# Waiting for the high part first in split-operand matmuls of a two-layer graph network, with f1 and f2 in separate calls and all engines reordered

**Trace summary.** The page is one execution under the profiler, slowest core; times in us unless marked ns, Lnnn a source line. Parts: engine busy times, 40 slices in busy tenths (PEclk is TensorE's granted clock), DMA queues, the critical chain, the costliest instruction groups (busy, mean ns, idle before and its releaser), DMA issues.

```text
span 190.5 us, 3772 instructions; the slowest of 8 cores (189.8 to 190.5 us)
## 1 busy us (share of the span) xinstructions
PE 179.5 (94%) x1272; PEld 165.0 (87%) x1272; DVE 146.7 (77%) x382; ACT 134.5 (71%) x284; POOL 109.6 (58%) x151
## 2 busy tenths in 40 slices
PE   3989989989999999999999999999879999999994
PEld 3869869968998998998988989999769988799794
DVE  2789889999658796675797688489985997899443
ACT  3439959989999999968987949862699266623310
POOL 4502499525277959568755396589376486635200
DMA  6999100484004340300000000300000000000113
GB/s 135 240 268 351 60 0 0 98 243 134 3 0 110 89 108 30 110 0 3 0 0 0 3 0 0 112 3 2 0 0 3 0 0 3 0 0 3 57 55 110
DMA packets 5474, 11.13 MB, mean 58 GB/s; under 512 B 968, under 2 KB 2896, under 8 KB 5328
## 3 DMA queue, kind: packets, MB, share of 16 engines
q1 hardware_dynamic: 5456, 10.90, 19.8%
HBM read 9.85 MB, written 1.05 MB: 57 GB/s over the span
## 4 chain that ended last, share of the span: by engine, by line
PE 67%; DVE 10%; DMA 6%; ACT 6%; POOL 3%; issue 3%; SPq 3%; ACTq 0%; DVEq 0%; POOLq 0%
PE banks L437 19%; PE banks L439 18%; PE banks L438 18%; DMA xb<-x 6%; PE banks L592 6%; PE banks L603 2%; DVE q L1298 2%; ACT p L932 2%; DVE stats L1250 2%; DVE pT_lo L1343 1%; POOL rstd L1757 1%; SPq L375 1%; DVE xb L1418 1%; DVE h_lo L1431 1%; ACT p L911 1%
## 5 line engine op out<-in xcount | busy, mean ns | idle before, releaser
L1343 DVE TENSOR_TENSOR pT_lo<-banks,pT_hi 128x512 fp32r<-128x512 f32 x40 | 26.2, 684 | 7.7 <-ACT pT_hi L854 7.2
L932 ACT ACTIVATE p<-p,nm 128x512 f32<-128x512 f32 x40 | 28.5, 724 | 0.0
L1298 DVE CUSTOM_DVE_ANT_0 q<-mask,banks,some 128x512 f32<-128x512 bf16 x36 | 25.0, 743 | 4.3 <-PE banks L556 2.2
L1736 POOL TENSOR_TENSOR h_lo<-yb,h_hi 128x512 fp32r<-128x512 f32 x14 | 18.0, 1298 | 14.5 <-ACT h_hi L854 14.5
L854 ACT ACTIVATE pT_hi<-banks 128x512 fp32r<-128x512 f32 x40 | 22.2, 596 | 5.5 <-PE banks L603 2.8
L1731 POOL TENSOR_SCALAR yb<-yb 128x512 f32<-128x512 f32 x20 | 13.0, 655 | 15.9 <-ACT yb L961 15.9
L437 PE MATMUL banks<-pT_hi,Wh_hi 128*128 128x256 f32 (+1 forms) x56 | 18.9, 338 | 0.0
L437 PE MATMUL banks<-Wo_hi,h_hi 128*128 128x256 f32 x64 | 18.4, 288 | 0.0
L439 PE MATMUL banks<-pT_hi,Wh_lo 128*128 128x256 f32 (+1 forms) x56 | 18.4, 329 | 0.0
L438 PE MATMUL banks<-pT_lo,Wh_hi 128*128 128x256 f32 (+1 forms) x56 | 18.4, 329 | 0.0
L439 PE MATMUL banks<-Wo_hi,h_lo 128*128 128x256 f32 x64 | 18.1, 282 | 0.0
(11 more groups left out here) (214 smaller groups left out, 623.5 us busy)
## 6 DMA issues: line engine op xcount, KB each, us to landing
p<-adj SPq DMA_DIRECT2D x2, 512.0 KB, 7.6
xb<-x SPq DMA_DIRECT2D x2, 512.0 KB, 10.1
p<-L_gnn_W_out SPq DMA_DIRECT2D x1, 1024.0 KB, 14.0
turned_heads<-W_heads_turned SPq DMA_DIRECT2D x1, 768.0 KB, 11.2
xa<-x SPq DMA_DIRECT2D x2, 256.0 KB, 2.8
y<-L_gnn_W_heads SPq DMA_DIRECT2D x2, 256.0 KB, 7.0
yb<-L_gnn_W_heads SPq DMA_DIRECT2D x2, 256.0 KB, 11.0
xa<-adj_turned SPq DMA_DIRECT2D x1, 512.0 KB, 5.3
```

The source lines that it names most:

```text
L932: nc.scalar.activation(p[:, t, :], p[:, t, :], ACT.Exp, bias=nm[:, n % 2, t:t + 1], accum_out=rsum[:, t:t + 1]).then_inc(unit_exp, 1)
L1298: nc.vector.tensor_tensor_reduce(out=q[:, t, :], in0=mask[:, t, :], in1=psum("row", n)[:, :], scale=some[:, t:t + 1] if n else 1.0, scalar ...
L1343: tt(lo, bank, f32(probs(n, 0, jt)[0]), ALU.subtract).then_inc(probs_lo, 1)
L1736: tt(lo, part, f32(hi), ALU.subtract).then_inc(elu_lo_made, 1)
```

**Timings so far.**

| | value |
|---|---|
| median of 3 runs | 192.84 us (192.61 to 192.95) |
| profiled execution's own time | 192.62 us |
| its span, slowest core (core 2) | 190.5 us (cores: 189.8 to 190.5) |
| granted TensorE clock | 1.000 on all eight cores |
| busy, PE / PEld / DVE / ACT / POOL | 94% / 87% / 77% / 71% / 58% of the span |
| chain that ended last | PE 67%, DVE 10%, DMA 6%, ACT 6%, POOL 3%, issue 3% |

**Task.**

```python
def reference(x, adj, ...):          # x: 16 x 512 x 256, adj: 512 x 512, int32
    def gat_heads(x, adj, W, a):     # W: H x F x O, a: H x 2O
        Wh = jnp.einsum('bnf,hfo->bhno', x, W)
        f1 = jnp.einsum('bhno,ho->bhn', Wh, a[:, :O])
        f2 = jnp.einsum('bhno,ho->bhn', Wh, a[:, O:])
        e = f1[:, :, :, None] + f2[:, :, None, :]
        e = jnp.where(e > 0, e, 0.01 * e)
        e = jnp.where(adj[None, None] > 0, e, -1e9)
        attn = jax.nn.softmax(e, axis=-1)
        return jnp.einsum('bhnm,bhmo->bhno', attn, Wh)

    # layer 0: four heads, then one output head, then a small feed-forward net
    h = relu(layernorm(x))
    g = elu(gat_heads(h, adj, W_heads, a_heads))             # 4 heads of 256
    g = transpose(g, (0, 2, 1, 3)).reshape(B, N, -1)
    out = elu(gat_heads(g, adj, W_out[None], a_out[None])[:, 0])
    y = relu(out @ w1 + b1) @ w2 + b2 + out
    x = x + layernorm(y) * ln_gamma + ln_beta
    # layer 1: messages
    h = relu(layernorm(x))
    mi, mj = h @ Wi.T, h @ Wj.T
    return x + deg * (mi + b) + adj @ mj
```

**Modification.**

`split3` is no longer used for most products. All matmuls that read the hi part of the late operand run first, after a wait on that hi part; those that read its lo part form a second loop after a second wait. This is done in `project_first`, `attention`, `half_attention`, `out_project`, `ffn_up`, `ffn_down`, `messages` and `gather`; the number of matmuls stays the same. `out_scalars` takes a third argument, so that f1 and f2 of a half are separate calls, and its consumers wait for each by its own count. The lists of all engines are reordered.

```diff
             def ffn_up(b, half):
 ...
+                pe.wait_ge(elu_hi_made, KC * unit(OUT, b) + half + 1)
+                for dt in range(KC):
+                    for k in range(KC):
+                        for i in range(2):
+                            mm(to[:, cols(dt, N // 2)], F1[i][:, k, cols(dt)], oh[0][:, k, cols(half, N // 2)],
+                               start=dt == 0 and k == 0 and i == 0, stop=False, skip_group_check=True)
                 pe.wait_ge(elu_lo_made, KC * unit(OUT, b) + half + 1)
                 for dt in range(KC):
                     for k in range(KC):
-                        last = split3(to[:, cols(dt, N // 2)], cut(F1, ALL, k, cols(dt)), cut(oh, ALL, k, cols(half, N // 2)),
-                                      dt == 0 and k == 0, k == KC - 1)
+                        last = mm(to[:, cols(dt, N // 2)], F1[0][:, k, cols(dt)], oh[1][:, k, cols(half, N // 2)],
+                                  start=False, stop=k == KC - 1, skip_group_check=True)
                 last.then_inc(up_psum, 1)
 ...
-            def out_scalars(b, half):
+            def out_scalars(b, half, j):
 ...
-                for j, done in ((1, f2_made), (0, f1_made)):
-                    for t in (2 * half, 2 * half + 1):
 ...
+                last.then_inc(f2_made if j else f1_made, 1)
 ...                                    # the list of PE, start
             project_first(1)
+            idle_first(4)
             weigh(1)
 ...
             weigh(3)
+            idle_attention(3)
             half_transposes(0, 0)
             feature_rows(0)
             project(0, 2, 0)
+            spread(1)
             feature_columns(0)
-            spread(1)
+            project(0, 2, 1)
             half_transposes(0, 1)
-            project(0, 2, 1)
+            idle_attention(3)
             half_attention(0, 0)
             spread(2)
-            idle_first(3)
             make_hT(1)
+            project(0, 3, 0)
             half_attention(0, 1)
-            project(0, 3, 0)
             transposes(1, 0)
             spread(3)
+            idle_between(3)
             transposes(1, 1)
 ...                                    # the list of PE, output heads
             out_project(1, 2)
             half_transposes(8, 0)
+            out_project(1, 3)
             half_transposes(8, 1)
-            out_project(1, 3)
+            spread(9)
             half_attention(8, 0)
-            spread(9)
             half_attention(8, 1)
+            half_transposes(9, 0)
             ffn_up(0, 0)
-            idle_output(4)
-            half_transposes(9, 0)
             ffn_up(0, 1)
 ...                                    # the list of DVE, output heads
             prob_lo(8, 0)
             prob_lo(8, 1)
+            out_scalars(1, 0, 1)
+            out_scalars(1, 1, 1)
+            out_scalars(1, 0, 0)
+            masked(9, 0)
+            out_scalars(1, 1, 0)
+            maximum(9, 0)
             prob_lo(8, 2)
-            out_scalars(1, 0)
-            out_scalars(1, 1)
             prob_lo(8, 3)
-            masked(9, 0)
+            masked(9, 1)
```

More of the change, by code:

```diff
@@ L514, in project_first @@
             def project_first(half):
+                pe.wait_ge(hT_hi, KC)
+                pe.wait_ge(wp_lo, 1)
+                to = [bank("proj0", 2 * half + tt, values_lo_made, half + 1) for tt in range(2)]
+                for tt in range(2):
+                    for k in range(KC):
+                        for i in range(2):
+                            mm(to[tt][:, 0:2 + O], hT[0][:, k, cols(2 * half + tt)], Wp[i][:, k, wa_at(0):2 * H + O],
+                               start=k == 0 and i == 0, stop=False, skip_group_check=True)
                 pe.wait_ge(hT_lo, KC)
-                pe.wait_ge(wp_lo, 1)
                 for tt in range(2):
-                    to = bank("proj0", 2 * half + tt, values_lo_made, half + 1)
                     for k in range(KC):
-                        last = split3(to[:, 0:2 + O], cut(hT, ALL, k, cols(2 * half + tt)), cut(Wp, ALL, k, slice(wa_at(0), 2 * H + O)),
-                                      k == 0, k == KC - 1)
+                        last = mm(to[tt][:, 0:2 + O], hT[1][:, k, cols(2 * half + tt)], Wp[0][:, k, wa_at(0):2 * H + O],
+                                  start=False, stop=k == KC - 1, skip_group_check=True)
                 last.then_inc(values_psum, 1)
@@ L617, in attention @@
                             pe.wait_ge(elu_made, KC * (n - 1) + ot + 1)
-                        last = split3(ps[OT[ot]][:, :], cut(values(b, u), ALL, jt, cols(ot)), cut(pT, ALL, jt), jt == 0, jt == NT - 1)
+                        v = cut(values(b, u), ALL, jt, cols(ot))
+                        for i in range(2):
+                            mm(ps[OT[ot]][:, :], v[i], pT[0][:, jt], start=jt == 0 and i == 0, stop=False, skip_group_check=True)
+                    pe.wait_ge(probs_lo, NT * n + jt + 1)
+                    for ot in range(KC):
+                        last = mm(ps[OT[ot]][:, :], values(b, u)[0][:, jt, cols(ot)], pT[1][:, jt], start=False, stop=jt == NT - 1,
+                                  skip_group_check=True)
                     last.then_inc(unit_attended, 1)
@@ L637, in half_attention @@
                                          (values_lo_made, 2 * head_count(b, u) + jt // 2 + 1)))
+                        pe.wait_ge(probs_hi, NT * n + 2 * half + jt // 2 + 1)
+                    for ot in range(KC):
+                        for i in range(2):
+                            mm(to[:, cols(ot, N // 2)], v[i][:, jt, cols(ot)], pT[0][:, jt, cols(half, N // 2)],
+                               start=jt == 0 and ot == 0 and i == 0, stop=False, skip_group_check=True)
+                for jt in range(NT):
+                    if jt % 2 == 0:
                         pe.wait_ge(probs_lo, NT * n + 2 * half + jt // 2 + 1)
                     for ot in range(KC):
-                        last = split3(ps[OT[half]][:, cols(ot, N // 2)], cut(WM if u == OUT else values(b, u), ALL, jt, cols(ot)),
-                                      cut(pT, ALL, jt, cols(half, N // 2)), jt == 0 and ot == 0, jt == NT - 1)
+                        last = mm(to[:, cols(ot, N // 2)], v[0][:, jt, cols(ot)], pT[1][:, jt, cols(half, N // 2)],
+                                  start=False, stop=jt == NT - 1, skip_group_check=True)
                     if half == 1:
@@ L663, in out_project @@
                                 if tt == 0 and k == 0:
-                                    pe.wait_ge(elu_lo_made, KC * unit(h, b) + half + 1)
+                                    pe.wait_ge(elu_hi_made, KC * unit(h, b) + half + 1)
                             elif half == 0 and tt == 0:
[L666 to L669, removed]
+                                pe.wait_ge(elu_hi_made, KC * unit(h, b) + k + 1)
+                            for i in range(2):
+                                mm(ps[AC[half]][:, cols(tt, O)], h2[0][:, k, cols(2 * half + tt)], Wo[i][:, KC * h + k],
+                                   start=h == 0 and k == 0 and tt == 0 and i == 0, stop=False, skip_group_check=True)
+                    pe.wait_ge(elu_lo_made, KC * unit(h, b) + (half + 1 if unit(h, b) in SPLIT else KC))
+                    for tt in range(2):
+                        for k in range(KC):
+                            last = mm(ps[AC[half]][:, cols(tt, O)], h2[1][:, k, cols(2 * half + tt)], Wo[0][:, KC * h + k],
+                                      start=False, stop=h == H - 1 and k == KC - 1, skip_group_check=True)
                     last.then_inc(head_summed, 1)
@@ L677, in ffn_up @@
                     pe.wait_ge(f1_made, 2 * NB)
+                    pe.wait_ge(f2_made, 2 * NB)
                     pe.wait_ge(outval_lo, 2 * NB)
                 to = bank("ffn1", 2 * b + half, relu_made, 2 * b + half + 1)
+                pe.wait_ge(elu_hi_made, KC * unit(OUT, b) + half + 1)
+                for dt in range(KC):
+                    for k in range(KC):
+                        for i in range(2):
+                            mm(to[:, cols(dt, N // 2)], F1[i][:, k, cols(dt)], oh[0][:, k, cols(half, N // 2)],
+                               start=dt == 0 and k == 0 and i == 0, stop=False, skip_group_check=True)
                 pe.wait_ge(elu_lo_made, KC * unit(OUT, b) + half + 1)
@@ L714, in messages @@
                 to = bank("lin", NT * b + t, own_added, NT * b + t + 1)
+                pe.wait_ge(h3T_hi, 2 * b + t // 2 + 1)
+                for k in range(KC):
+                    for i in range(2):
+                        mm(to[:, :], h2[0][:, k, cols(t)], WmT[i][:, k], start=k == 0 and i == 0, stop=False, skip_group_check=True)
                 pe.wait_ge(h3T_lo, 2 * b + t // 2 + 1)
                 for k in range(KC):
-                    last = split3(to[:, :], cut(h2, ALL, k, cols(t)), cut(WmT, ALL, k), k == 0, k == KC - 1)
```

(96 more changed lines are left out.)

295 lines of the change are left out of this document (143 added, 152 removed).

**Forecast.** PE bounds the kernel where saturated, so gains come only at the start and output heads: 1.2 + 0.4 + 0.5 + 0.5 + 0.1 = 2.7 us at best, taken as 2.3 us, giving 190.5 us, range 188.9 to 192.3 us.

**Outcome.** Faster: a run takes 0.57% less time than it did.

The changed kernel takes 192.15 us (median of 17 runs, 190.48 to 193.51) against 193.02 us for the kernel before. The ratio is 0.9943, 95% interval 0.9916 to 0.9970. That is faster, but by 0.6% where 1.2% was forecast: the predicted time was 190.5 us in a range of 188.9 to 192.3 us. The ratios compare fast runs alone, those within about 1.5% of the fastest run of the same kernel.

What follows compares the result with a forecast made beforehand.

Steps and rivals of the forecast that it cites:

- the start, put at a gain of 0.1 us: At the start: waits of 0.6 and 0.5 us may go, seven more idle matmuls cost 0.8 us; together 0.1 us gained.
- The middle brings nothing: Middle of the kernel: PE is saturated and the matmul count unchanged, so reordering there brings nothing by itself.
- 1.2 us at ffn_up from starting on the hi part: Output heads: eight of twelve ffn_up matmuls need only the hi part, so waits shrink from 2.1 to about 0.9 us.
- 0.5 us for bringing unit 9 forward: Output heads: f2 of both halves ahead of f1 and spread(9) earlier bring unit 9 forward, 0.5 us of PE's time.
- 0.5 us for the four idle matmuls: After the first ffn_up: the four idle matmuls are gone, which gives 0.5 us.
- 0.4 us at the messages from starting on the hi part of h: Waits for the lo part of h: 0.4 of their 0.5 us gained.
- The strongest way to the other side: Output heads: half_transposes(9, 0) stalls PE until about 140.4 us ahead of ready ffn_up; with start costs, 193.6 us.

**Why the prediction was partly right.**

The main cause of the gain: TensorE finished the first feed-forward products, near 143 us, 1.28 us sooner. VectorE starts the mask of the second graph's output head (unit 9) 2.6 us earlier (131.68 against 134.24 us), TensorE transposes that unit in front of the first feed-forward product instead of behind it, and the products are written so that they can start on the hi part. By this and what followed, cores at full clock (a listed mean clock of at least 0.999) fell from about 190.2 to 188.1 us, which is 2.1 us and near the 2.3 us that the forecast took.

The time is that of the slowest of eight cores, and there 0.87 us were left (193.02 to 192.15 us). 11 of the 17 runs of the changed kernel had a core with a lower granted clock (below 0.995 on average); their median was 192.52 us, that of the other six 190.99 us. One such core was traced: it stood idle three times at the start, had half the clock behind it and lost 2.7 us. That this is why the median kept so little is argued from these runs and not tested. In a second set, with such a core in 4 of 10 runs, the ratio was 0.9916 (0.9869 to 0.9964), about 1.6 us; the two intervals overlap.

The forecast was 190.5 us, the result 192.15 us, inside the range of 188.9 to 192.3 us and on the right side, with less than half of the gain (0.87 of 2.3 us). The step that failed is the start, put at a gain of 0.1 us: the sum counted what one undisturbed core gains as the gain of the slowest core, and gave the idle stretches and low clock of single cores no term. Where the sum came near, on the cores at full clock, it did so partly by luck, since several of its terms had the wrong mechanism.

- **The middle brings nothing: right.** TensorE was called saturated there, being busy for all of the 10 us from 50 to 60 us. The transposes of unit 7 start at 116.51 us before and 116.52 us after.
- **1.2 us at ffn_up from starting on the hi part: the size is near what the stretch gave, the mechanism was wrong.** The stretch from unit 7 to the second feed-forward product of the first graph gave 1.28 us, all terms together. With only the matmul bodies and waits of the change, in the old order, cores at full clock went from 190.2 to 189.9 us. The first feed-forward product, ffn_up, then started 1.2 us earlier (137.29 us), but the transposes of unit 9 still had to wait for VectorE's normalised rows and stood idle 0.79 us before 140.58 us. The prediction read the 1.52 us in front of ffn_up as time to be had, and in the changed kernel that wait is gone; a second bound, the softmax of unit 9, ended at 140.65 us right behind it.
- **0.5 us for bringing unit 9 forward (f2 ahead of f1, spread(9) earlier): the term that was mis-sized, and only part of its cause.** The mask of unit 9 starts 2.56 us sooner. Of this 0.69 us comes from two f1 products moved behind it; most of the rest comes from two lo parts of unit 8's probabilities that no longer stand in front of it, a move that the forecast did not count. The mask is on the path: delaying it by 1.1 us made the transposes 0.9 us later and cores at full clock 0.8 us slower (188.4 to 189.2 us). With ffn_up put back in front of the transposes, and the four idle matmuls with it, cores at full clock stood 2.2 us higher than in the changed kernel (190.6 against 188.4 us).
- **0.5 us for the four idle matmuls: not a term of its own.** They stood in front of rows that were ready only at 140.65 us, so they filled a wait. The kernel with the new bodies alone kept them and still had 0.79 us of idle time behind them.
- **0.4 us at the messages from starting on the hi part of h: wrong for most of it.** On the same core the longer of the two waits was 0.34 us before and 0.39 us after; the shorter one, 0.18 us, went. The code offers a reason that no run tested: messages(0, 0) writes the PSUM bank from which VectorE still reads the transposed h, and `bank` makes it wait for `h3T_lo`, the lo part, whatever the product waits for. The messages and gathers gained another 0.8 us from 154 to 182 us, which no run took apart.
- **Start, put at 0.1 us: near for cores at full clock** (unit 6 at 106 us 0.07 us later), **the step that failed for the slowest core.** The terms given, 0.6 + 0.5 - 0.8 us, make 0.3 us and not 0.1 us; the change adds 13 idle matmuls there and not ten; and the two waits stood at 25 and 41 us. None of it is about what the slowest core meets before 20 us. There the time does hang on avec, the attention vectors that TensorE's first products read: with avec made one call of VectorE earlier the kernel took 190.62 us (cores at full clock at 187.7 us), beside 192.01 us (188.4 us) for the changed kernel on the same chip, and with avec later still it took 194.90 us, every run with at least two cores below 0.995. The two intervals of the first pair overlap (0.9828 to 0.9926 and 0.9869 to 0.9964), so the 1.4 us between them is less certain than the 2.9 us of the second. But the change did not itself make avec late. In its new place avec stands behind a shift that waits for GpSimd, and still it was ready 4.00 us after VectorE's first statistics, against 4.03 us in the kernel before, on seven of eight cores each. So moving avec forward is a further gain and not the repair of a loss.
- **The strongest way to the other side** was transposes stuck in front of a ready ffn_up, with 193.6 us. TensorE did stand idle in front of the transposes, but for 0.68 us and until 138.06 us, not 140.4 us, since the unit itself came 2.4 us earlier. The engine did start ffn_up later than before for it (138.88 against 138.50 us) and was still ahead after it.

Both halves of the change are needed. The new order with the old waits took 201.26 us (ratio 1.0389), the new waits in the old order 193.07 us (ratio 0.9968, 0.9928 to 1.0007), both together 192.01 us on that chip (ratio 0.9916, 0.9869 to 0.9964). The forecast treated them as terms that add.

The low clock follows idle time in the records: on core 0 of the changed kernel's profiled run TensorE stood idle 0.89, 0.67 and 1.24 us between 7 and 13 us and was granted 0.50 of 2.4 GHz from 14 to 16 us. The last of these waits was for the lo parts of the first input, transposed, behind a mask that waited 1.18 us for the adjacency matrix. In the kernel before, core 0 stood idle 0.61, 0.55 and 0.67 us in the same stretch and kept the full clock. The Trainium skill, page "TensorE: Matmul & The Clock Gate", section "What's actually happening", says that the default state is throttled and activity releases the throttle; the trace agrees, with 0.50 behind the idle stretches and 1.00 again from 18 us on, after continuous work. What the low clock cost there beside the waits can be read off: core 0 was 1.18 us behind core 4 at the first product with hT_lo (12.95 against 11.77 us) and 2.63 us behind at the second half of the first projection (17.24 against 14.61 us), so 1.45 us came at the low clock.

Still open is how often a core falls to the low clock, and whether the change adds to that. The kernel before had such a core in 21 of 55 runs. The changed kernel had one in 11 of 17 runs in one set and 4 of 10 in another, together 15 of 27, which is too few to call the share higher. With avec forward it was 2 of 6, too few to call it lower. The fall need not come at the start either: with ffn_up back in front of the transposes all ten runs had such a core, and on one that was traced the clock was 0.53 from 140 to 142 us, behind a wait of 1.4 us. What is shown is the time with and without such a core, and the waits for avec, not the share.

**What to carry to other kernels.**

A wait in front of a saturated engine's next call is worth only the distance to the next bound: before counting it, look up when the input of the call behind it was ready. Splitting a wait into a hi and a lo part pays when the other engines' lists are reordered to use it, and the two can't be judged apart. When the time is that of the slowest of eight cores, a gain counted on an undisturbed core need not reach it; look at every core's first 20 us: a call that waits for a third engine (here a shift behind GpSimd) is better not put in front of one that feeds TensorE.

**What was not expected of the hardware.**

A list tuned for one set of waits is very sensitive to them: the same order with the waits for the lo part back cost 9.1 us of span on cores at full clock (188.4 to 197.5 us), while the longest single wait behind the start was 1.6 us.

The record of the granted clock can miss a slow stretch. In the kernel with the first shift back in front (the one of 194.90 us), core 3 is listed at clock 1.000, with 1.00 in each stretch from 14 to 18 us:

```profile
14.00:16.00 2.00, 1.95 (x5) 1.00 1.05 344
16.00:18.00 2.00, 2.00 (x9) 1.00 1.04 325
```

Its timeline shows products of 128x258 listed at 0.42 us and starting 0.21 us apart, as on core 0 of the changed kernel where the clock was listed at 0.50, and 0.28 us and 0.12 us apart from 19.6 us on:

```profile
16.75 0.42 PE L525 MATMUL banks<-Wp_hi,hT_hi 128*128 128x258 f32 x1
16.96 0.42 PE L525 MATMUL banks<-Wp_lo,hT_hi 128*128 128x258 f32 x1
...
19.60 0.28 PE L525 MATMUL banks<-Wp_hi,hT_hi 128*128 128x258 f32 x1
19.72 0.28 PE L525 MATMUL banks<-Wp_lo,hT_hi 128*128 128x258 f32 x1
```

That core's span was 193.1 us. The pace of equal matmuls is the better witness. Counts of cores by their listed clock, as used above, are lower bounds, and the cores called at full clock include some that were slow for a stretch.
